# The attention edge stage of a graph network: y0 products on ScalarE, one outer product of 1,152 columns, slots in rotation

**Profile.** The page is one execution under the profiler, slowest core; times in us unless marked ns, Lnnn a source line. Parts: engine busy times, 40 slices in busy tenths (PEclk is TensorE's granted clock), DMA queues, the critical chain, the costliest instruction groups (busy, mean ns, idle before and its releaser), DMA issues. The chain is left out here.

```text
span 6683.7 us, 115797 instructions
## 1 busy us (share of the span) xinstructions
PE 5262.3 (79%) x27971; PEld 3981.1 (60%) x27971; DVE 5127.3 (77%) x16105; ACT 2438.6 (36%) x7499; POOL 3693.2 (55%) x3603
## 2 busy tenths in 40 slices
PE   2767676649999788886888888888888846688886
PEld 2544444435555655555788887888788845555555
DVE  5866666628888399985888888888888867679996
ACT  0111111128998433333333333333333322233332
POOL 0277777756776277771544444454454413257773
PEclk9999999999999799997888888888888866689998
DMA  4133333325556244452332333332232434434444
GB/s 190 45 98 92 92 96 89 97 71 130 132 132 128 67 111 112 111 105 75 83 78 76 76 78 79 75 78 77 78 79 75 69 85 118 108 89 112 113 112 82
DMA packets 542761, 633.98 MB, mean 95 GB/s; under 512 B 248790, under 2 KB 422646, under 8 KB 540390
## 3 DMA queue, kind: packets, MB, share of 16 engines
q0 software_dynamic: 160448, 283.14, 20.6%
q1 hardware_dynamic: 345382, 306.79, 15.4%
q10 hardware_dynamic: 36864, 43.27, 1.9%
HBM read 441.83 MB, written 199.61 MB: 96 GB/s over the span
## 5 line engine op out<-in xcount | busy, mean ns | idle before, releaser
L702 POOL DMA_INDIRECT l_nodes<-table,l_pay x1536 | 1523.0, 992 | 746.7 <-issue 405.0
L790 PE MATMUL pair<-l_msg,l_hot 128*128 128x384 f32 (+1 forms) x3072 | 1213.1, 540 | 180.4 <-DVE l_msg L860 154.2
L726 ACT ACTIVATE l_scaled<-l_nodes,l_pay 128x160 f32<-128x160 f32 x2560 | 858.1, 415 | 901.9 <-DMA l_nodes<-table,l_pay 680.8
L1392 POOL DMA_INDIRECT att_there<-table2s,att_pay x512 | 532.8, 1041 | 1034.4 <-DVE att_m L576 787.6
L790 PEld LDWEIGHTS pair<-l_msg,l_hot 128*128 128x128 f32 x3072 | 580.0, 199 | 615.1 <-issue 431.5
L443 PE MATMUL pair<-now,place_hot_t 26*128 26x128 f32 x1664 | 658.2, 497 | 0.0
L1410 ACT ACTIVATE att_m_t<-pair 96x128 f32<-96x128 f32 x1024 | 279.2, 273 | 954.1 <-PE pair L1486 954.1
L1392 POOL DMA_INDIRECT att_here<-table2d,att_pay x512 | 539.9, 1054 | 156.0 <-issue 156.0
L524 POOL DMA_INDIRECT sorted_s<-place_pay,sorted_row x416 | 413.6, 994 | 310.5 <-issue 310.5
L1486 PE MATMUL pair<-ident,att_m 128*128 128x128 f32 x3072 | 555.1, 298 | 0.0
L423 ACT ACTIVATE now<-pair 26x128 f32<-26x128 f32 x832 | 222.2, 267 | 889.9 <-PE pair L441 888.6
(11 more groups left out here) (340 smaller groups left out, 11454.3 us busy)
## 6 DMA issues: line engine op xcount, KB each, us to landing
krow<-keyrow SPq DMA_DIRECT2D x104, 512.0 KB, 5.3
agg<-l_acc SPq DMA_DIRECT2D x256, 192.0 KB
value<-att_value ACTq DMA_DIRECT2D x128, 320.0 KB
sum_value<-value SPq DMA_DIRECT2D x128, 320.0 KB
agg<-l_acc SPq DMA_DIRECT2D x128, 240.0 KB
l_nodes<-table,l_pay POOLq DMA_INDIRECT x1536
sorted_s<-fill SPq DMA_DIRECT2D x8, 2208.0 KB
l_pay<-sorted_s SPq DMA_DIRECT2D x128, 138.0 KB
```

The lines of the kernel that those rows point to most:

```text
L702: pool.indirect_dma_start(out=nodes[b][:, g, :], out_offset=None, in_=table, in_offset=bass.IndirectOffsetOnAxis(ap=pay[b][:, g, 1:2].bitc ...
L726: act.activation(scaled[j.mod(2)][:, g, i, :], nodes[b][:, g, :], ACT.Copy, scale=y).then_inc(scaled_made, 1)
L790: mm = pe.matmul(sum_ps[j.mod(2)], hot[j.mod(2)][:, g, :], msg[j.mod(2)][:, g, :], start=(g == 0), stop=(g == G - 1))
L1392: pool.indirect_dma_start(out=rows[:, g, :], out_offset=None, in_=table, in_offset=bass.IndirectOffsetOnAxis(ap=pay[b][:, g, at:at + 1].bi ...
```

**Old kernel.**

| | before |
|---|---|
| time, median of three runs | 6703.94 us |
| time of the profiled execution | 6685.52 us |
| its span | 6683.7 us |
| TensorE busy (PE) | 5262.3 us (79%) |
| VectorE busy (DVE) | 5127.3 us (77%) |
| GpSimd busy (POOL) | 3693.2 us (55%) |
| ScalarE busy (ACT) | 2438.6 us (36%) |
| first to last gather of the attention edge stage | 3167.1 to 5317.5 us |

**Task.**

```python
def _cg_tp(s, v, y0, y1, w_ss, w_sv, w_vs, w_vv0, w_vv1):
    out_s = concat([w_ss * s * y0[:, None], w_vv0 * (einsum('eci,ei->ec', v, y1) / SQRT3)], axis=-1)
    out_v = concat([(w_sv * s)[:, :, None] * y1[:, None, :], w_vs[..., None] * v * y0[:, None, None],
                    w_vv1[..., None] * (cross(v, y1[:, None, :]) / SQRT2)], axis=1)
    return out_s, out_v
...
msg_s = (s_n @ Ws_src)[src] + (s_n @ Ws_dst)[dst]          # node tables, gathered per edge
msg_v = einsum(v_n, Wv_src)[src] + einsum(v_n, Wv_dst)[dst]
w1 = rbf @ W_rbf                                            # 224 weights per edge
m1_s, m1_v = _cg_tp(msg_s, msg_v, y0, y1, <the five parts of w1>)
a = leaky_relu(m1_s @ W_alpha, 0.2); a = sum(a * alpha_dot) # 4 logits per edge
val_s = m1_s @ Ws_val; val_v = einsum('ecx,cd->edx', m1_v, Wv_val)
val_v = val_v * sigmoid(val_s @ Wg)[..., None]; val_s = sigmoid(val_s)
m2_s, m2_v = _cg_tp(val_s, val_v, y0, y1, w2_ss, ...)
h = concat([m2_s @ Ws_vlin, einsum('ecx,cd->edx', m2_v, Wv_vlin)])
```

**Change tried.** The loop over pairs of slots becomes a loop over four slots with a rotation of the buffers (four payload tiles, two of nearly all others, among them feat, lin and the scratch tiles). The products with y1 become one outer product per row, 3 x 96 columns, 1,152 columns per slot (pairs), of which dot and cross product take sums and differences of parts; the doubled components and the copies of y0 and y1 go, and the tables have 160 columns instead of 224. The products with y0 go to ScalarE as copies with a scale per partition, twelve per slot (four of 160, four of 64, four of 96 columns). In the first product the vector part of s and y1 is no longer formed before the turn: m1 has 352 columns in three turned blocks instead of 480 in four, its mix gives a term (a_ps) that VectorE multiplies with y1 afterwards (spread_a, joined). The radial products use 64 of the 128 rows of the turned payload each. ScalarE also takes lin and a_ps out of PSUM. TensorE mixes a unit behind the turn of the next one through both the firsts and the seconds of a step, and the stores move to SyncE's queue. The core of the diff (new lines of the stage, and the lines around it that matter):

```diff
@@ constants, tables of node stage 1
-WRAP = CS + 5 * CV
...
-    tab_w = WRAP if layer == 1 else D
+    tab_w = D
...
-                if layer == 1 and (step - lag - 3) % GT == GT - 1 and among(step - lag - 3):
-                    wrap((step - lag - 3) // GT)
...
-    "rbf": (G * WD, G * 224), "first_s": (96, 160), "first_v": (128, 32), "second_s": (96, 64), "second_v": (128, 32),
+    "rbf": (G * WD, 448), "first_s": (96, 160), "first_v": (128, 32), "first_bx": (128, 64), "second_s": (96, 64), "second_v": (128, 32),
...
@@ attention_edges, tiles
...
+        pay = [sb(f"pay{b}", [P, G, WD]) for b in range(4)]
+        here, there, feat, scaled = (two(n, [P, G, D]) for n in ("here", "there", "feat", "scaled"))
+        m1, m2 = two("m1", [P, G, 352]), two("m2", [P, G, 480])
         m_t = [sb(f"m_t{h}", [P, 512]) for h in range(2)]
         at_in = sb("pay_t", [G * WD, P])
+        vec_a, lin = two("vec_a", [P, G, CV]), two("lin", [P, G, CS])
+        sig = two("sig", [P, G, 96])
@@ attention_edges, GpSimd
...
+            def gather(j):
+                b = j.mod(2)
+                past(pool, feat_made, j - 2)
                 settle(pool, passed)
+                loaded(pool, j)
                 settle(pool, passed)
                 for rows, table, at in ((there[b], d.table2s, 1), (here[b], d.table2d, 30)):
                     for g in range(G):
...
@@ attention_edges, ScalarE
...
+            def take(j):
+                b = j.mod(2)
+                past(act, mixed, j)
+                act.activation(vec_a[b][:, :, :], a_ps, ACT.Copy).then_inc(taken, 1)
+                yield
+                act.activation(lin[b][:, :, :], mix_ps[:, :, 0:CS], ACT.Copy).then_inc(taken, 1)
+                yield
+                act.activation(sig[b][:, :, :], mix_ps[:, :, CS:CS + 96], ACT.Sigmoid).then_inc(taken, 1)
+                yield
+                past(act, m2_turned, j - 2, G)
+                past(act, taken, j, 3)
                 for g in range(G):
+                    act.activation(m2[b][:, g, 0:CS], sig[b][:, g, 0:CS], ACT.Copy, scale=y0_of(j, g)
+                                   ).then_inc(gate_scaled, 1)
+            def scale_vectors(j):
+                b = j.mod(2)
+                past(act, gate_steps, j, GATE)
+                for g in range(G):
+                    to = m2[b][:, g, 96:].rearrange("p (i c) -> p i c", i=3)[:, :, CS:CS + CV]
+                    act.activation(to, vv[b][:, g, :, :], ACT.Copy, scale=y0_of(j, g)).then_inc(vec_scaled, 1)
+            def copy_value(j):
+                b = j.mod(2)
+                past(act, mixed2, j)
+                if (j - 2).real():
+                    act.wait_ge(stored[b], Turn(j.n - b, j.r).times(16))
+                for h in range(2):
+                    act.activation(value[b][:, 2 * h:2 * h + 2, :],
+                                   s.bank[2 + h][:, 0:2 * D].rearrange("p (g c) -> p g c", g=2), ACT.Copy
+                                   ).then_inc(value_made, 1)
+            def scale_feat(j):
+                b = j.mod(2)
+                past(act, feat_made, j)
+                past(act, product_steps, j - 2, PRODUCT)
+                for g in range(G):
+                    act.activation(scaled[b][:, g, :], feat[b][:, g, :], ACT.Copy, scale=y0_of(j, g)
+                                   ).then_inc(scaled_made, 1)
+            def step(j):
+                if (j + 2).real():
+                    copy_attr(j + 2)
+                if j.real():
+                    for g in range(G):
+                        copy_m(j, g)
+                parts = take(j) if j.real() else iter(())
+                for g in range(G):
+                    if (j - 1).real():
+                        copy_m2(j - 1, g)
+                    next(parts, None)
+                if (j - 1).real():
+                    copy_value(j - 1)
+                if j.real():
+                    scale_vectors(j)
+                if (j + 2).real():
+                    scale_feat(j + 2)
+            turns(act, step, 2, 1)
@@ attention_edges, TensorE
...
+            def radial(j):
+                past(pe, at_copied, j)
+                past(pe, product_steps, j - 1, PRODUCT)
                 settle(pe, passed)
+                for g in (0, 2, 1, 3):
+                    h, m = g // 2, g % 2
+                    mm = pe.matmul(w_ps[:, g, 0:224], at_in[64 * h:64 * (h + 1), :],
+                                   wt["rbf"][64 * h:64 * (h + 1), 224 * m:224 * (m + 1)], start=True, stop=True,
+                                   skip_group_check=True)
+                    if m == 1:
+                        mm.then_inc(w_made, 1)
+            def turn_first(j, g):
+                if g == 0:
+                    past(pe, product_steps, j, PRODUCT)
+                    settle(pe, passed)
+                pe.transpose(m_ps[g % 2][0:96, 0:P], m1[j.mod(2)][:, g, 0:96], s.ident[:, :])
+                for i in range(2):
+                    mm = pe.transpose(m_ps[g % 2][:, P * (i + 1):P * (i + 2)],
+                                      m1[j.mod(2)][:, g, 96 + P * i:96 + P * (i + 1)], s.ident[:, :])
+                mm.then_inc(m_turned, 1)
+            def mix_first(j, g):
+                mt = m_t[g % 2]
+                if g == 0:
+                    past(pe, gate_steps, j - 1, GATE)
+                    past(pe, value_made, j - 2, 2)
+                past(pe, m_copied, j - 1, 2 * G, 2 * g + 2)
+                settle(pe, passed)
+                pe.matmul(mix_ps[:, g, 0:D], mt[0:96, 0:P], wt["first_s"], start=True, stop=True, skip_group_check=True)
+                pe.matmul(a_ps[:, g, :], mt[0:64, P:2 * P], wt["first_v"][0:64, :], start=True, stop=True,
+                          skip_group_check=True)
+                pe.matmul(mix_ps[:, g, D:D + CV], mt[64:128, P:2 * P], wt["first_v"][64:128, :], start=True, stop=True,
+                          skip_group_check=True)
+                mm = pe.matmul(mix_ps[:, g, D + CV:D + 3 * CV], mt[:, 2 * P:3 * P], wt["first_bx"], start=True, stop=True,
+                               skip_group_check=True)
+                if g == G - 1:
+                    mm.then_inc(mixed, 1)
...
+            def step(j):
+                if (j + 2).real():
+                    turn(j + 2)
+                units = [(turn_first, mix_first, j, g) for g in range(G) if j.real()]
+                units += [(turn_second, mix_second, j - 1, g) for g in range(G) if (j - 1).real()]
+                for n, (turned_by, mixed_by, i, g) in enumerate(units):
+                    turned_by(i, g)
+                    if n > 0:
+                        before = units[n - 1]
+                        before[1](before[2], before[3])
+                if (j + 2).real():
+                    radial(j + 2)
+                if units:
+                    last = units[-1]
+                    last[1](last[2], last[3])
+            turns(pe, step, 2, 1)
@@ attention_edges, VectorE
...
+            def outer(st, pairs, v, j):
+                return st.did(dve.tensor_tensor(pairs, spread(v, 2, 3), spread(y_of(j), 3, 96), ALU.mult))
+            def of_pair(pairs, b, a):
+                return pairs[:, :, b, CV * a:CV * (a + 1)]
+            def add(j):
+                b = j.mod(2)
+                fetched(dve, j)
+                past(dve, product_steps, j - 2, PRODUCT)
+                past(dve, scaled_made, j - 2, G)
+                dve.tensor_tensor(feat[b][:, :, :], here[b][:, :, :], there[b][:, :, :], ALU.add).then_inc(feat_made, 1)
+            def product(j):
+                b = j.mod(2)
+                st = Steps(dve, product_steps)
+                st.base = j.times(PRODUCT)
+                past(dve, m_turned, j - 2, G)
+                loaded(dve, j)
+                past(dve, feat_made, j)
+                pairs, xs, sc, m = pairs1[b][:, :, :, :], feat[b][:, :, 0:CS], scaled[b], m1[b]
+                bx = m[:, :, 160:].rearrange("p g (i c) -> p g i c", i=3)
+                w = w_ps
+                at1 = outer(st, pairs, feat[b][:, :, CS:], j)
+                past(dve, w_made, j, 2)
+                st.did(dve.tensor_tensor(m[:, :, 96:160], w[:, :, CS:2 * CS], xs, ALU.mult))
+                st.wait(at1)
+                at2 = st.did(dve.tensor_tensor(sum2[b][:, :, :], of_pair(pairs, 0, 0), of_pair(pairs, 1, 1), ALU.add))
+                for i in range(3):
+                    a, c = (i + 1) % 3, (i + 2) % 3
+                    at3 = st.did(dve.tensor_tensor(crossed[b][:, :, i, :], of_pair(pairs, c, a), of_pair(pairs, a, c),
+                                                   ALU.subtract))
+                st.wait(at2)
+                at4 = st.did(dve.tensor_tensor(dot[b][:, :, :], sum2[b][:, :, :], of_pair(pairs, 2, 2), ALU.add))
+                past(dve, scaled_made, j, G)
+                st.did(dve.tensor_tensor(m[:, :, 0:CS], w[:, :, 0:CS], sc[:, :, 0:CS], ALU.mult))
+                st.did(dve.tensor_tensor(bx[:, :, :, 0:CV], spread(w[:, :, 128:160], 2, 3),
```

(155 more changed lines are left out.)

242 lines of the change are left out of this document (48 added, 194 removed).

**Predicted.** The prediction took TensorE's floor of about 13.3 us a slot as the bound, plus 1 us for ScalarE's tail, giving 14.4 instead of 17.0; over 128 slots 330 us less, hence 6,380 us, between 6,240 and 6,530.

**Effect.** New time over old: 1.133, so slower.

| | before | after |
|---|---|---|
| median time | 6697.27 us (4 runs) | 7585.2 us (4 runs) |
| ratio, 95% interval | | 1.133 (1.130 to 1.136) |
| span of the profiled execution | 6683.7 us | 7581.4 us |
| first to last gather of the stage | 3167.1 to 5317.5 us | 3162.3 to 6187.0 us |
| mean granted clock of TensorE, whole span | 0.91 | 0.753 |

The account below looks back on a forecast made before the run.

Parts of the forecast that it names:

- The step that failed: TensorE in the attention edge stage: eight turn-and-mix units at 1.27 us take 10.2 us, floor about 13.3 us a slot.
- VectorE was forecast to fall: Attention edge stage: fewer elements and 26 instead of 35 instructions bring VectorE from 14.4 to about 11.5 us a slot.
- ScalarE was forecast at 11.7: Attention edge stage: twelve scaled copies add at most 5.0 us, two reads about 0.65, less 0.4: about 11.7 us a slot.
- GpSimd stayed out of it: Attention edge stage: GpSimd's eight gathers at 1.04 us each stay below VectorE's about 11.5 us a slot.
- The radial products, put at about 2.6 us: TensorE's radial products in a slot, about 2.6 us, a term of its floor of about 13.3 us.
- The sum of 14.4 us a slot: Forecast slot length in the attention edge stage, with 1 us added for ScalarE's tail; 17.0 us before.
- the 1 us added for ScalarE's tail: Between slots, 4 to 5 us of ScalarE copies cover only about 3 us of TensorE work; 1 us a slot added.
- The way to end slower that was named: ScalarE paces the edge stage, its tail uncovered: 18.0 us a slot, 6,830 us; slower at all had chance 0.05.

**Why the prediction was wrong.**

The forecast was 6,380 us, a gain of 320; measured were 7585.2 us, a loss of 888 against the 6697.27 us measured beside it, and a slower kernel had been given a chance of 0.05.

**The step that failed** is the one that priced TensorE: that one turn-and-mix unit follows the other after 1.27 us, eight of them in 10.2 us, and that a slot therefore needs about 13.3 us of TensorE. That price was read from a stretch at the upper clock level and held to stay. In the changed kernel a unit takes 2.42 us and TensorE is busy 21.9 us of a slot of 24.0 us, at a granted clock of 0.50 for 2,900 us on end, where the kernel before had 0.89.

**The main cause** is where the new order puts the four radial products on TensorE. In the kernel before, the clock fell in most slots too, in or just behind the pause at the slot's end, but radial products of 128 rows and two turns followed that pause, and behind them the clock was back, for 15.2 us in the mean (108 such stretches in 124 slots). The change puts the radial products between the last turn and the last mix of a step, and its stage has no stretch at the upper level at all. Moving only them in the kernel before took it from 6675.2 to 7118.7 us and the clock from 0.89 to 0.66: the clock still came back behind the radial passes, but so late in the slot that it held for only 6.8 us until the next pause. Putting only them back, in a version of the changed kernel with 128-row passes and earlier scaled copies, took the time from 7542.5 to 6664.1 us and the clock from 0.51 to 0.81. The Trainium skill ("TensorE: Matmul & The Clock Gate", Part 1) says that the lower level is the default and that activity releases it; the trace agrees that it is where the stage begins and stays (0.50 from 3150 us on). With the scaled copies earlier TensorE was busy 95% of the time by the profile and still did not leave it (0.50). Why the units of turn and mix do not bring it back stays open.

**The second part** is the 64-row pairs: alone in the kernel before they cost 372 us (7053.7 us, clock 0.70), though eight radial passes went from 3.33 to 1.86 us at half clock. In the changed order, radial passes of 128 rows alone let the clock come back in 87 short stretches (0.55 instead of 0.50), yet won no time (7636.3 us), as the passes themselves are longer. Moving the radial products back alone, with pairs and late scaled copies left in, gave 7157.4 us, at a clock of 0.55; by estimate over half of these 428 us is not clock but the wait for ScalarE, which the products now fill (a slot at half clock takes 22.2 us instead of 24.1). With pairs and late copies undone too it was 6664.1 us. How those 493 us divide between pairs and copies was not tried.

**What else was forecast.** VectorE was forecast to fall from 14.4 to about 11.5 us a slot and took 10.6; ScalarE was forecast at 11.7 and took 9.6; GpSimd stayed out of it at 7.8. The radial products, put at about 2.6 us, took 1.86 us even at half clock. The sum of 14.4 us a slot was never reached by the change itself. A version with the radial products in front, 128-row passes and earlier scaled copies had slots of 14.55 and 14.29 us, mostly or wholly at the upper level; that they lie so near is in part luck, as the 1 us added for ScalarE's tail was meant for scaled copies that this version has elsewhere. It is still only 0.3% faster than before, since about every third slot lost the clock (21.9 us).

**The way to end slower that was named,** ScalarE as the pacer at 18.0 us a slot and 6,830 us, was not what happened. ScalarE was busy 40% of the stage; moving its eight scaled copies out of TensorE's way alone won 143 us (7442.5 us), with the clock unchanged at 0.50.

**What to carry to other kernels.**

A duration on TensorE belongs to a clock level: before a price is carried into a new order, look in the trace for what the engine did ahead of each rise and each fall, and ask how much of the work lies between them in the new order. A reordering that adds no work can cost more than the waits it was meant to remove, as with the radial products here (443 us in the old kernel by their place alone). When one engine is nearly always busy and all its instructions have grown longer at once, read the clock before looking for a wait.

**What was not expected of the hardware.**

- The units of turn and mix keep the upper level but did not bring it back: in the kernel before they followed each other at 1.27 us with the clock at 1.00, and in the changed kernel, 2.42 us apart and without a pause between most of them, the clock stayed at 0.50 through the whole stage.
- A longer busy stretch did not mean more clock: in the changed order with 128-row passes the clock came back 120 times while TensorE waited about 2 us a slot for ScalarE (0.59 over 2,900 us, in the fastest of its five executions), and 17 times once that wait was gone (0.51). Why is open.
- Two 64-row passes in the two halves of the array run side by side: their starts lie 0.01 us apart in the timeline of the changed kernel below, and eight of 224 columns take 1.86 us instead of 3.33 at half clock. The Trainium skill ("TensorEngine Tiling (Array Packing)", Key Properties) says that different tiles can execute in parallel; the trace agrees. In the kernel before, what it gave in passes it took back in clock (372 us).

```profile
4199.80 0.42 PE L1465 MATMUL pair<-w_first_v,att_m_t 64*128 64x32 f32 x1
...
4199.81 0.42 PE L1467 MATMUL pair<-w_first_v,att_m_t 64*128 64x32 f32 x1
...
4213.18 1.86 PE L1441 MATMUL pair<-w_rbf,att_pay_t 64*128 64x224 f32 x8
```
